# A two-layer transformer block on eight cores: own half first, the first weights in two transfers, turned down products and matmuls of zeros in TensorE's gaps

## What was changed

The list of steps becomes four, one for each engine, with another order at the front and the end: of the two streams the own one goes first, and the context's keys and values for layer 1 are computed after the second stream's cross-attention. The slab of first weights is cut in two transfers (the fold's, then the cross-attention's). TensorE gets `idle` steps, matmuls of zeros into a free bank: 24 at the start, 4 and 4 in the front, 24 after the output product. Rows of constants and biases are padded from 64, or 16, to 128 partitions with zeros; VectorE clears them at the start. The variance of the context rows is aggregated with a third triple of constants. In the second mixture, the down products of 14 planes are turned (weights stationary, 256 columns moving) and turned back at the end, the shared expert is done first, the token weights are the raw scores in two f16 parts, and their normalisation is applied to the sum at the end. The picks of the top values lose one copy each. The output is stored in two parts.

```diff
+SLAB_B = [("wkT", P), ("wvT", P), ("wq", P), ("mha_oT", P)]
...
+PE_ORDER = """
+    set.idle/24/6 own.x_turn set.fold_w set.fold_bias own.fold set.context_kv set.idle/4/3 other.x_turn
+    set.query_keys other.fold own.n1_turn own.scores set.value_out other.n1_turn
+    set.ctx_turn other.scores set.idle/4/0 own.probs_turn own.ca other.probs_turn other.ca set.ctx_rows1 own.n2_turn own.lin1
+    set.ctx_turn1 own.lin2 other.n2_turn other.lin1 own.y_turn own.gate0 own.hidden/0 own.hidden/1 other.lin2 own.out/0
+    own.hidden/2 own.out/1 own.hidden/3 own.out/2 own.hidden/4 own.out/3 own.hidden/5 own.out/4 other.y_turn
+    own.hidden/6 own.out/5 other.gate0 own.hidden/7 own.out/6 other.hidden/0 own.out/7 other.hidden/1
+    other.out/0 other.hidden/2 other.out/1 other.hidden/3 other.out/2 own.lat_turn other.hidden/4
+    other.out/3 own.q_rows other.hidden/5 own.k_rows other.out/4 other.hidden/6 other.out/5 other.hidden/7
+    own.k_turn/0 own.k_turn/1 other.out/6 own.q_turn/0 own.q_turn/1 own.v_rows other.out/7 late.attn/0
+    late.attn/1 other.lat_turn late.attn/2 late.attn/3 other.k_rows late.attn/4 late.attn/5 other.v_rows
+    late.attn/6 other.k_turn/0 other.k_turn/1 late.attn/7 late.attn/8 late.attn/9 late.attn/10 late.attn/11
+    late.attn/12 late.attn/13 late.attn/14 late.attn/15 late.attn/16 late.attn/17 late.wo_first late.attn/18
+    late.wo set.idle/24/5 late.z_turn late.route late.gate_up/0 late.gate_up/1 late.gate_up/2 late.shared late.gate_up/3
+    late.gate_up/4 late.gate_up/5 late.gate_up/6
+    late.comb1_turn late.gate_up/7 late.weights/1 late.weights/2 late.down/1 late.weights/3
+    late.down/2 late.gate_up/8 late.weights/4 late.down/3 late.weights/5 late.down/4 late.gate_up/9 late.weights/6
+    late.down/5 late.weights/7 late.gate_up/10 late.down/6 late.weights/8 late.gate_up/11 late.down/7
+    late.weights/9 late.gate_up/12 late.down/8 late.weights/10 late.gate_up/13 late.down/9 late.weights/11
+    late.gate_up/14 late.down/10 late.weights/12 late.gate_up/15 late.down/11 late.weights/13 late.gate_up/16 late.down/12
+    late.weights/14 late.down/13 late.weights/15 late.down/14 late.weights/16 late.down/15 late.turn_back late.down/16
+"""
+
+ACT_ORDER = """
+    own.x_turn other.x_turn set.query_keys own.n1_turn own.scores other.n1_turn set.ctx_turn
+    other.scores own.probs_turn set.split/1 other.probs_turn set.ctx_rows1 own.n2_turn set.ctx_scaled own.lin1 set.split/4
+    set.split/5 set.split/2 other.n2_turn set.split/0 other.lin1 set.split/6 own.y_turn own.hidden/0
...
+POOL_ORDER = """
+    own.x_stats own.fold other.x_stats set.context_kv set.ctx_stats other.fold own.n1_norm set.value_out
+    other.n1_norm own.ca other.ca set.ctx_unit set.ctx_scaled set.split/1 set.split/4 set.split/5
+    set.split/2 own.lin2 own.n3_norm set.b2_parts set.split/0 set.split/6 other.lin2 other.n3_norm
+    set.split/7 set.split/8 own.moe_back set.split/3 own.q_rows own.k_norm other.moe_back
+    other.k_norm set.split/9 late.attn/9 set.split/10 set.split/11 set.split/12 late.wo late.no_norm late.score_low late.gate_up/0
+    late.gate_up/1 late.gate_up/2 late.gate_up/3 late.gate_up/4 late.gate_up/5 late.gate_up/6
+"""
+
...
+DVE_ORDER = """
+    own.x_stats own.x_norm set.fold_w set.fold_bias own.fold set.context_kv other.x_stats own.n1_norm
+    other.x_norm set.bias_halves set.context_v set.ctx_stats other.fold own.scores set.value_out other.n1_norm
+    set.ctx_norm own.probs set.consts other.scores own.ca other.probs own.n2_norm
+    other.ca set.ctx_unit set.ctx_rows1 set.ctx_halves own.lin1 other.n2_norm own.lin2 set.ctx_turn1 own.n3_norm set.b2_parts
+    own.y_norm other.lin1 set.shift own.y_turn own.gate0 other.lin2 own.out/0 own.out/1 other.n3_norm
...
-        ones = sb("ones", [2 * QUAD, P], F16)
-        bias_rows = sb("bias_rows", [2 * QUAD, 2 * P + H0 * M], F16)
+        ones = sb("ones", [P, P], F16)
+        still = sb("still", [P, 2 * P], F16)
+        bias_rows = sb("bias_rows", [P, 2 * P + H0 * M], F16)
...
-        cstat, cmv, cve, crstd = (sb(n, [M, w]) for n, w in (("cstat", 6), ("cmv", 2), ("cve", 1), ("crstd", 1)))
+        cstat, cmv, cve, crstd = (sb(n, [M, w]) for n, w in (("cstat", 9), ("cmv", 2), ("cve", 1), ("crstd", 1)))
...
+            sp.dma_start(slab[IN_B], slabs_in[IN_B]).then_inc(slab_in[IN_B], 16)
...
+            sp.wait_ge(cleared, ROWS_CLEARED)
+            sp.dma_start(sel0[0:PARTS * E0, :], sel0_in).then_inc(small_in, 16)
...
+                if name == "idle":
+
+                    for _ in range(count):
+                        mm(PS[:, at, 0:SH], still[:, 0:P], still[:, :], start=True, stop=True)
...
-                    if h == OTHER:
-                        pe.wait_ge(vc_ready, 1)
+                    pe.wait_ge(*((vp_ready, 1) if h == OTHER else (ctx_feat, 1)))
...
                     mm(one(dst).rearrange("p (t c) -> p t c", t=NT), sel0[:, tile(k)],
-                       b2p[:, :].unsqueeze(1).broadcast_to([PARTS * E0, NT, P]), start=True, stop=False)
+                       b2p[:, :].unsqueeze(1).broadcast_to([P, NT, P]), start=True, stop=False)
...
+                elif name == "weights":
+                    if k == 1:
+                        pe.wait_ge(combT_ready, 1)
+                    if k >= 3:
+                        pe.wait_ge(act_ready, k - 2)
+                    mm(one(WEIGHT_PS[k % 2]), sel1[:, tile(k - 1)], comb1T[:, :], start=True, stop=True)\
+                        .then_inc(w1_psum, 1)
+                elif name == "shared":
+                    pe.wait_ge(*gated_plane(0))
+                    for t in range(NT):
+                        last = mm(SHARED_PS[:, tile(t)], slots[0][:, tile(t)], W("sh_downT"), start=True, stop=True)
+                    last.then_inc(prod_psum[LATE], 1)
                 elif name == "down":
 
-                    if k < EP:
-                        if k == 0:
-                            pe.wait_ge(combT_ready, 1)
-                        if k >= 2:
-                            pe.wait_ge(act_ready, k - 1)
-                        mm(one(WEIGHT_PS[k % 2]), sel1[:, tile(k)], comb1T[:, :], start=True, stop=True)\
-                            .then_inc(w1_psum, 1)
-                    p = k - 1
-                    if p >= 0:
-                        pe.wait_ge(act_ready, p + 1)
+                    pe.wait_ge(act_ready, k)
+                    if k <= TURNED_PLANES:
+                        last = mm(FFN_T, W("downT", k - 1), slots[k], start=(k == 1), stop=(k == TURNED_PLANES))
+                        if k == TURNED_PLANES:
+                            last.then_inc(ffn_psum, 1)
+                    else:
                         for t in range(NT):
-                            last = mm(FFN_PS[:, tile(t)], fa[:, p % 3, tile(t)],
-                                      W("downT", p) if p < EP else W("sh_downT"),
-                                      start=(p + t == 0), stop=(p == PLANES - 1 and t == NT - 1))
-                        last.then_inc(ffn_psum, 1)
-
-            for stream, step in ORDER:
+                            last = mm(FFN_PS[t], slots[k][:, tile(t)], W("downT", k - 1),
+                                      start=(k == TURNED_PLANES + 1), stop=(k == EP))
+                            if k == EP:
+                                last.then_inc(ffn_psum, 1)
+                elif name == "turn_back":
+                    pe.wait_ge(ffnT_copied, 1)
+                    for t in range(NT):
+                        mm(FFN_PS[t], ffnT[:, tile(t)], ident, start=False, stop=False)
+
+            pe.wait_ge(cleared, STILL)
...
+                elif name == "score_high":
+                    act.wait_ge(sig_ready, 1)
+                    copy(scorp[:, 0, :, :], scor[:, :, :], CS).then_inc(high_done, 1)
+                elif name == "turn_back":
+                    act.wait_ge(ffn_psum, FFN_TURNED)
+                    copy(ffnT[:, :], FFN_T).then_inc(ffnT_copied, 1)
...
-                    then(v.bn_stats(cstat[:, :], ctx_rows[:, :]))
+                    dve.wait_ge(ctx_in_sb, 16)
+                    then(v.bn_stats(cstat[:, 0:6], ctx_rows[:, :]))
                     then(v.bn_aggr(cmv[:, :], cstat[:, :]))
-                    v.tensor_scalar(cve[:, :], cmv[:, 1:2], EPS, None, ALU.add).then_inc(ctx_stats, 1)
+                    v.tensor_scalar(cve[:, :], cmv[:, 1:2], 1.0, EPS, ALU.subtract, ALU.add).then_inc(ctx_stats, 1)
...
-                            .then_inc(kvb_ready, 1)
+                    v.tensor_scalar(vT0[:, :], bank(1, SA)[:, M:2 * M], W("bv"), None, ALU.add)
+                    then(v.tensor_scalar(kT0[:, :], bank(1, SA)[:, 0:M], W("bk"), None, ALU.add))
+                    by_head(kT0, Kb)
+                elif name == "context_v":
+                    by_head(vT0, Vb)
...
-            def pick(k, values, n, mx, top, hit):
+            def pick(k, values, n, mx, hit):
 
                 for t in range(NT):
-                    last = v.max(mx[:, t, :], values[:, t, 0:n])
```

(81 more changed lines are left out.)

184 lines of the change are left out of this document (104 added, 80 removed).

## What the kernel has to compute

```python
# per core: 256 rows of one of four sequences, its own half; the other half is computed too, for its keys and values
x = x + layer0_attention(layernorm(x), ctx)       # self-attention with a diagonal mask = a linear map; then
                                                  # cross-attention to 32 context rows, 8 heads; then a feed-forward 128-512-128
x = x + moe0(layernorm(x))                        # 8 experts 128-128-128, top 2, weights = the raw scores
x = x + layer1_attention(ctx, layernorm(x), mask) # q from x; keys and values from [layernorm(ctx), x]; 8 heads of 64,
                                                  # q and k normalised, softmax, @ Wo, layernorm
logits = layernorm(x) @ gate_weight.T             # moe1: 32 experts of 64 plus a shared one of 128
scores = sigmoid(logits); sfc = scores + bias     # the best 4 of 8 groups, then the best 6 experts in them
tw = take(scores, topk_idx); tw = 2.5 * tw / (sum(tw) + 1e-20)
out = sum_e tw_e * (silu(xf @ g_e.T) * (xf @ u_e.T)) @ down_e.T + shared
x = x + out
```

## Where the time went without the edit

| | |
|---|---|
| time, median of 2 runs | 160.23 us (159.41 to 161.05) |
| the profiled execution's own time | 159.37 us |
| span of its slowest core | 157.6 us (the eight: 153.8 to 157.6) |
| TensorE busy | 127.9 us (81%) |
| VectorE busy | 88.9 us (56%) |
| ScalarE busy | 71.8 us (46%) |
| GpSimd busy | 60.2 us (38%) |
| chain that ended last | TensorE 55%, VectorE 24%, issue 6%, ScalarE 5%, GpSimd 5%, DMA 3% |
| longest loads, issue to landing | 2176 KB 17.6 us, 1360 KB 20.5 us, 1024 KB 12.6 us |

### One profiled run, no edit

How to read it: one execution, slowest core, us unless ns; L and a number is a source line. 1 busy time by engine, 2 the same in 40 slices (tenths; PEclk the granted TensorE clock), 3 DMA queues, 4 the chain that set the end, 5 groups by cost and what they waited for, 6 DMA issues and landing times.

```text
span 157.6 us, 2351 instructions; the slowest of 8 cores (153.8 to 157.6 us)
## 1 busy us (share of the span) xinstructions
PE 127.9 (81%) x813; PEld 93.7 (59%) x813; DVE 88.9 (56%) x290; ACT 71.8 (46%) x145; POOL 60.2 (38%) x84
## 2 busy tenths in 40 slices
PE   0389997668578999969769899999981596999993
PEld 0164533556446866644446688989971473777772
DVE  1396557774688088994998337021227385445451
ACT  3010332545334025437786879877733285221210
POOL 3225304679768016460919105972201135400000
PEclk9999999999965599999999999999999659999999
DMA  6998997000000000000000000000000000000000
GB/s 154 210 314 303 398 261 291 3 0 0 6 1 0 0 0 4 2 2 0 0 0 4 0 0 0 4 0 0 0 4 0 0 0 0 0 6 2 0 0 33
DMA packets 2092, 7.89 MB, mean 50 GB/s; under 512 B 544, under 2 KB 1104, under 8 KB 1696
## 3 DMA queue, kind: packets, MB, share of 16 engines
q1 hardware_dynamic: 1744, 7.64, 15.5%
q10 hardware_dynamic: 336, 0.10, 0.3%
HBM read 7.61 MB, written 0.13 MB: 49 GB/s over the span
## 4 chain that ended last, share of the span: by engine, by line
PE 55%; DVE 24%; issue 6%; ACT 5%; POOL 5%; DMA 3%; SPq 1%; DVEq 0%; POOLq 0%
PE PS L631 8%; PE PS L500 7%; PE PS L739 7%; DVE s_X L1257 4%; PE PS L442 4%; PE PS L444 3%; PE PS L443 3%; DMA s_X<-x 3%; DVE s_stat L1148 3%; DVE s_nrm L1163 2%; PE PS L685 2%; PE PS L733 2%; PE PS L431 2%; PE PS L686 2%; POOL s_rstd L978 2%
## 5 line engine op out<-in xcount | busy, mean ns | idle before, releaser
L978 POOL TENSOR_TENSOR s_rstd<-s_ve,s_mhalf 128x2 f32<-128x2 f32 x14 | 10.0, 711 | 29.3 <-DVE s_ve L1158 29.2
L880 ACT ACTIVATE s_pr<-PS,s_shift,s_rnk 128x256 f32<-128x256 f32 x32 | 16.2, 560 | 4.0 <-PE PS L686 3.9
L631 PEld LDWEIGHTS PS<-s_vt,s_pr 128*128 128x128 f32 x128 | 15.8, 191 | 1.0 <-issue 0.2
L631 PE MATMUL PS<-s_vt,s_pr 128*128 128x65 f32 x128 | 16.4, 271 | 0.0
L816 ACT ACTIVATE s_er<-PS,s_slab 128x256 f32<-128x256 f32 x16 | 7.5, 471 | 12.2 <-PE PS L444 12.2
L903 ACT ACTIVATE s_er<-PS 128x256 f32<-128x256 f32 x17 | 6.5, 384 | 14.2 <-PE PS L444 13.3
L739 PE MATMUL PS<-s_slab,s_pr 128*128 128x128 f32 x68 | 11.8, 299 | 0.0
L587 PE MATMUL PS<-s_slab,s_er 128*128 128x128 f32 x64 | 11.4, 301 | 0.0
L993 POOL TENSOR_TENSOR s_nnk<-s_ssk,s_mhalf 128x8 f32<-128x8 f32 x4 | 6.9, 1721 | 11.8 <-DVE s_ssk L1285 11.6
L442 PE MATMUL PS<-s_xh,s_gbuf 128*128 128x256 f16 x34 | 10.3, 303 | 0.0
L443 PE MATMUL PS<-s_xl,s_gbuf 128*128 128x256 f16 x34 | 10.3, 303 | 0.0
(11 more groups left out here) (234 smaller groups left out, 314.4 us busy)
## 6 DMA issues: line engine op xcount, KB each, us to landing
s_gbuf<-slab SPq DMA_DIRECT2D x1, 2176.0 KB, 17.6
s_slab<-slab SPq DMA_DIRECT2D x1, 1360.0 KB, 20.5
s_slab<-slab SPq DMA_DIRECT2D x1, 1024.0 KB, 12.6
s_slab<-slab SPq DMA_DIRECT2D x1, 768.0 KB, 8.5
s_RW<-rows SPq DMA_DIRECT2D x1, 532.0 KB, 6.9
s_slab<-slab SPq DMA_DIRECT2D x1, 516.0 KB, 10.1
s_slab<-slab SPq DMA_DIRECT2D x1, 404.0 KB, 4.6
s_X<-x SPq DMA_DIRECT2D x2, 128.0 KB, 3.7
```

The costliest lines, as they stand in the source:

```text
L631: last = mm(PV[g][t][:, h % HG * DV:(h % HG + 1) * DV], both(pr[:, n % SLOTS, :], j)[:, tile(t)], vt[:, 2 * kp + j, h, :], start=False, st ...
L880: last = nc.scalar.activation(both(pr[:, k % SLOTS, :], j), both(SIM[SIM_BANK[k]], j), ACT.Exp, bias=shift[:, :], scale=rnk[:, hf, t, hd:h ...
L978: g.tensor_tensor(rstd[:, s, :], ve[:, s, :], mhalf[:, 0:NT], ALU.pow).then_inc(rstd_ready[s], 1)
```

## On the chip

Slower: a run takes 3.5% more time than it did.

The changed kernel takes **166.26 us** (median of 11 runs) beside 160.61 us for the one before (10 runs): a ratio of 1.035, with a 95% interval of 1.031 to 1.040. The change makes the kernel slower; 143 us had been forecast.

What follows compares the result with a forecast made beforehand. The prediction held that no one engine bounds the kernel and three stretches are mis-paced: front, middle and end. Its sum was 160.2 - 9.5 - 1 - 6.5 = 143 us, range 138 to 150.

Steps and rivals of the forecast that it cites:

- The own scores would end near 12.3 us and the probabilities be turned near 16: Front, TensorE's chain: own scores' end near 12.3 us instead of 20.8, the probabilities' turn near 16 instead of 27.4.
- Moving the context's keys and values out of the own chain would free it: Front: keys and values no longer between own scores and turn; gain 9 to 10 us, capped by expert weights' landing, splits.
- The zeros at the start lift TensorE's clock sooner: Front: TensorE works at the low level; 24 matmuls of zeros start it while the inputs land.
- The middle gains 1 us from bias products on 128 rows: Middle: bias products cost about 0.1 us less each, some hidden behind VectorE; 1 us in all, attention unchanged.
- The end gains 6 to 7 us: End: cheaper planes give 3.6 us, clock and shorter pick 3 us more, held back by ScalarE; gain 6 to 7 us.
- a forecast of 1.18: End: each later plane takes 1.18 us instead of 1.51 with the down product turned; 11 planes give 3.6 us.
- the 3 us for clock and pick: End: the clock and the shorter pick give 3 us more, held back by ScalarE's table load and early planes.
- The zeros after the output product: End: they should keep TensorE up where it stood still from 118.9 to 123.5 us and then was granted 0.51.
- The way to the other side: Zeros don't hold the clock, clears delay first statistics, own-first order moves the wait to the other half: 161 us; slower 0.01.

## Afterwards

### Why the prediction was wrong

**The main cause.** The new order of steps in the front of the kernel costs 15.3 us. With the change kept whole but for that order (the old one, through the front, on all four engines; the 4 and 4 matmuls of zeros there gone too) the kernel took 150.99 us, beside 166.26 for the change and 160.6 to 160.9 for the kernel before. So the rest of the change brings 9.9 us, and the order takes all of them and leaves the kernel 5.65 us slower than before. Three pieces of it were seen; the first was run by itself, and the border between the other two is uncertain by 1 to 2 us:

- *The context's block (its keys and values for layer 1), 6.3 us.* Moved behind both cross-attentions, its keys came late to GpSimd, which norms them (38.3 to 43.0 us on the slowest core, after 16 us of which GpSimd had waited 14.7). ScalarE, VectorE and TensorE had the context's next steps in their lists ahead of the own feed-forward, whose input was ready: ScalarE alone stood still for 4.2 us. Then four splits of weights on GpSimd held back the root of the own feed-forward's statistics (to 51.9 us), which cost some 1.6 us more on six of the cores. From the own feed-forward's first product to that root it took 13 us (median of the cores) instead of 7.0. Moved back alone, the kernel took 159.99 us, and this stretch 6.6. Left late, but with two of the splits ahead of it and the own feed-forward ahead of the context's next steps and of the other splits, the kernel took 160.87, and the stretch 6.4.
- *The own half first at the start, 3.2 us.* With the block back and the start also in the old order the kernel took 156.78 us. The own half did not gain by going first: its scores began at 17.9 us (median) in the changed kernel and at 18.1 in the kernel before. The other half's second root came about 4 us later (19.6 against 15.2).
- *The other half's probabilities behind the own product on VectorE: most of the last 5.8 us*, by the traces; it was not run alone. With both the block and the start in the old order, but the probabilities still behind, TensorE idled 3.1 us, its granted clock went to 0.50, the low level, on all eight cores, and the own second norm's turn came 4.2 us later (median) than with the old order all through.

**Point by point.**

- *The own scores would end near 12.3 us and the probabilities be turned near 16.* Wrong: 19.4 and 26.1 us on the slowest core, and 20.2 and 26.0 by the medians of the eight. The forecast summed the own half's chain as if it were alone. On the slowest core the own norm was ready at 12.5 us, but TensorE's list had the other half's turn, the query keys and the other half's fold ahead of the own turn, which ran at 17.0.
- *Moving the context's keys and values out of the own chain would free it, and only the landing of the 2.2 MB would cap the gain, at 9 to 10 us.* Wrong, and the step that turned the sign: the front lost 10.3 us. The forecast looked at what the block blocked on TensorE. It did not look at what waited for the block: a late norm on GpSimd, then ScalarE, VectorE and TensorE, with the own feed-forward behind in their queues, and splits of weights ahead of its root. The weights had landed at about 24 us and lay there until GpSimd reached them at 45.5.
- *The zeros at the start lift TensorE's clock sooner.* Right for the first products only: the own fold's first took 0.49 us on all eight cores, 0.80 without the zeros, and without them the kernel took 168.8 us instead of 166.3. But in the own-first order TensorE then waited 3.4 us for the other half's norm, and its granted clock fell to 0.50 on all eight cores. The score product took 0.70 us on three of them and 1.22 on five; with the old order it took 0.67 on all eight, as there the clock had fallen too, but was back at 1.00 by 16.5 us, ahead of the scores. With the old order the own last norm also came 4.0 us sooner than before the change (40.9 against 44.9); how much of that is the zeros' was not measured.
- *The middle gains 1 us from bias products on 128 rows.* Not seen: the stretch took 76.4 us instead of 75.7, though each such product took 0.1 us less (the next one starts 0.11 us later instead of 0.21). With the old order in the front the stretch took 75.1 us, 0.6 less than before.
- *The end gains 6 to 7 us.* Mis-sized: 4.5 us (32.6 to 28.1). The plane was sized well, 1.20 to 1.21 us against a forecast of 1.18, though its old parts were not read quite right: the next product started 0.55 us after the old down product, not 0.65, and the rest was a wait ahead of the 64-row product. Eleven planes at 0.30 us less are 3.3 of the 4.5 us. What failed is the 3 us for clock and pick, of which that leaves 1.2. The zeros after the output product held the high level on three of eight cores only, and taken out they changed nothing: 166.45 us. Two cores, 4 and 5, also ran over 145 to 157 us at a granted 0.81, and took 30.4 and 30.0 us for the end where core 6 took 27.2.
- *The way to the other side* was named in large part, zeros that don't hold the clock and an own-first order that moves the wait to the other half, whose chain then meets the splits. It was given far too small a chance, and too small a price (161 us). One of its parts did not come: the clears on VectorE did not hold up the first statistics (first root at 4.3 us, and 4.4 before). And it did not name what cost most, the own half waiting for the context. A new order on every engine is a new schedule, and one chain's sum is no forecast of it.

On the strict order of the queues the Trainium skill, page "PSUM — Partial Sum Buffer", section "Engine vs sequencer instructions", says that ScalarE, VectorE and GpSimd work off theirs first in, first out, and that matmuls start and complete in program order. The traces agree: the own turn at 17.0 us, with its input ready at 12.5, is one such case, and the sums at 29.57 us, with their input ready at 26.9, another.

### What to carry to other kernels

When a block is moved out of one engine's way, follow it to its consumers on the other engines: look for the engine that will stand idle until it comes, and for what stands behind it in that engine's queue. A "this stream first" order pays only if every queue on the way has that stream's step next and its input ready; otherwise the second stream's wait is paid by both. And put work that only needs loaded data, as splits of weights, into an engine's gaps instead of behind a step that arrives late.

### What the runs showed of the hardware that had not been expected

- A gap is paid twice. With the other half's probabilities behind the own product, TensorE waited 3.11 us for its input on all eight cores, and all eight read a granted 0.50, the low level (1.2 GHz), over 31.7 to 33.0 us; on core 3 the 4.3 us of work behind the gap ran so. The kernel without the gap kept 1.00 (2.4 GHz) over 32 to 36 us on all eight.
- The granted clock reads 1.00 in the first 22 us of the kernel before, while on six of its eight cores the score product takes the time of the low level (1.19 against 0.70 us). So the length of like products has to be read beside it. Right behind the 24 matmuls of zeros the length was that of the high level on all eight cores (0.49 us against 0.80), and a wait of 3.4 us later lost it again.
- A granted 0.81, between the two levels, came on cores 4 and 5 of the changed kernel over 145 to 157 us, while all cores of the kernel before read 0.97 to 1.00 over 135 to 155 us. The Trainium skill, page "TensorE: Matmul & The Clock Gate", section "Seeing it yourself", tells of a current limiter that takes a whole die to 13/16 of the clock, which is 0.81, once a third core on it runs dense matmuls. The value agrees; that it holds for a whole die does not show here, since cores 6 and 7 of the same die read 1.00.
